# Output stage of the expert attention: fp32 output products replaced by three FP32R products of large and rest parts

## The chip, the cores and the metric

The kernel runs on all 8 cores of one Trainium2 chip. Each core computes one half of one of four batches. The metric is device microseconds of the slowest core. The engines are called here TensorE (PE), VectorE (DVE), ScalarE (ACT), GpSimd (POOL) and SyncE (SP).

## The reference, cut to what matters

Two layers, each an attention-like part and a feed-forward-like part around a residual stream `x` of 1024 tokens by 128. Layer 0 has a state-space scan and then an attention with value and output experts; layer 1 has a plain attention and a mixture of experts. The part changed here is the last line of the expert attention (8 heads of 64, 8 experts a head, one expert chosen per token and head):

```
gates = sigmoid(x @ w_gate);  sel = argmax(gates);  gm = one_hot(sel) * gates
values = einsum('bhne,ehdk,bnd->bhnk', gm, value_experts, x)
out = softmax(causal(q k^T * SCALE)) @ values
out = einsum('bhne,ehkd,bhnk->bhnd', gm, output_experts, out)
return out.sum(axis=1)
```

## The kernel before, in words

Each engine has a program of its own, written out in order, and waits on counting semaphores. `Steps` names the counts: `.step("w3")` increments, `wait_ge(*x.upto("w3"))` waits. The engines' queues run strictly in the order written.

The expert attention (`att_pe`, `att_act`, `att_pool`, `att_dve` with `moe` true) has four rounds of two heads. In a round TensorE makes scores of 16 steps `s0` to `s15`, ScalarE takes their exponentials `e0` to `e15`, GpSimd (in the last round also VectorE, for odd steps, line 1847) adds them up for the row sums (line 1743), TensorE weighs the values (line 1518). At the end of a round come the row sums on TensorE (line 1530), ln and exp on ScalarE (lines 1643, 1648), and VectorE's division of `O` (line 1827). `O[:, r]` is 128 (two heads of 64) by 1024 tokens in fp32.

Then comes the output stage, the subject here. `OUT_STEPS` lists (round r, expert e), with e = -1 for the gate. For e = -1 TensorE spreads the gate of each token over the 64 rows of each head (line 1560, fp32, `gwide` by `gT`), and VectorE multiplies `O[:, r]` by it in place. For e of 0 to 7 TensorE spreads the 0/1 choice of expert e (line 1562, bf16, `wide` by `hotT`) into a pair of PSUM banks, VectorE multiplies `O[:, r]` by it into `masked` (line 1866), and TensorE multiplies the result by the output expert `wo_e[:, r % 2, e]` in fp32 (line 1573), adding into banks 0 and 1 over all 32 (r, e). Each line stands for two instructions of 512 tokens; an fp32 product is recorded as two passes. `wo_e` holds the weights of two rounds; SyncE loads rounds 2 and 3 (line 1153) when the products of round 0 and 1 are over. TensorE makes the selection of step n, then the product of step n - 1; selections take turns in two pairs of banks, masked products in two buffers.

After the last product VectorE adds the gated result to the residual stream (line 1754), and the layer norm of the next layer begins (lines 439 and on), whose output the next attention's projections need. The next attention's weights are rounded by ScalarE (`round_weights`) and GpSimd (`rest_of_weights`) as soon as their DMA has landed, during the output stage.

An FP32R product of three parts is used elsewhere already: `product_of_parts` (lines 643 to 645) multiplies large by large, large by rest and rest by large; ScalarE's copy to an FP32R tile makes the large part, a subtraction of it the rest (lines 1590 and 1598 for the value weights).

Of the kernel before, what the change touches and what calls it, by code (L numbers as in the profile page):

```python
# [13 lines left out]
F32 = mybir.dt.float32  # L14
# [9 lines left out]
T = 1024  # L24
# [83 lines left out]
def adaln_kernel(nc, A, out, parts_dram):  # L108
# [5 lines left out]
    with ctx:  # L114
# [33 lines left out]
        def packed(name):  # L148
# [92 lines left out]
        cv.at = place  # L241
        poT = cv.take(8, P)
        wo_at = place
        wo_e = cv.take(2, NE, P)

        at_KA, at_QA = (arena_at + 4 * cv.at + 4 * n * 4 * T for n in range(2))
# [6 lines left out]
        masked = cv.take(2, T)  # L253
        cv.at = place
        Pq = cv.take(2, 2, T)
        cv.at = place
        vtmp1 = cv.take(2, NE, HD)
# [25 lines left out]
            nc.alloc_sbuf_tensor_at(n, [P, 2, 2, m], F32R, offset=o)[:]  # L283
            for n, m, o in (("wqk_hi", 2 * HD, hi_at), ("wqk_lo", 2 * HD, arena_at),
                            ("wv_hi", NE * HD, hi_at + 4 * 8 * HD), ("wv_lo", NE * HD, arena_at + 4 * 8 * HD)))
        wqk_both = wqk.rearrange("d a h s k -> d a h (s k)")
        wv_both = wv.rearrange("d a h e k -> d a h (e k)")

# [858 lines left out]
        def outputs_sp(sp):  # L1147

            for r in range(mo.n):
                sp.wait_ge(*sf_dve.upto("x1"))  # L1150
                if r >= 2:
                    sp.wait_ge(*mf_pe.upto(f"o{OUT_STEPS.index((r - 2, NE - 1))}"))
# [182 lines left out]
        class Attention:  # L1335
# [41 lines left out]
            def added(self, u, r):  # L1377
# [7 lines left out]
        NOUT = len(OUT_STEPS)  # L1385
        mf_pe = steps("mf_pe", sum([[f"g{n}"] * (n < NOUT) + [f"o{n - 1}"] * (n > 0 and OUT_STEPS[n - 1][1] >= 0)
                                    for n in range(NOUT + 1)], []))
        mf_dve = steps("mf_dve", [f"w{n}" for n in range(NOUT)] + ["x0", "x1"])
        af_pe = steps("af_pe", ["out"])
        af_dve = steps("af_dve", ["x0", "x1"])  # L1390

# [12 lines left out]
        def att_pe(pe, moe):  # L1404
# [143 lines left out]
            if moe:  # L1548

                pe.wait_ge(*S.s_act.upto("e15", 3))  # L1550
                pe.wait_ge(*gt_pool.upto("best"))
                for n in range(NOUT + 1):
                    if n < NOUT:
                        r, e = OUT_STEPS[n]
                        if n >= 2:
                            pe.wait_ge(*mf_dve.upto(f"w{n - 2}"))
                        for i, t in enumerate((slice(0, HALF), slice(HALF, T))):
                            o = bank(2 + 2 * (n % 2) + i)
# [5 lines left out]
                    if n > 0 and OUT_STEPS[n - 1][1] >= 0:  # L1564
                        r, e = OUT_STEPS[n - 1]
                        if e == 0:
                            pe.wait_ge(wo_dma[r % 2], (r // 2 + 1) * 16)
                        if n == 2:
                            pe.wait_ge(*S.s_act.upto("o", 3))
                            pe.wait_ge(*S.t_act.upto("ln", 3))  # L1570
                        pe.wait_ge(*mf_dve.upto(f"w{n - 1}"))
                        for i in range(2):
                            last = mm(bank(i), wo_e[:, r % 2, e, :], v2(masked[:, e % 2, :])[i], start=(n == 2), stop=(n == NOUT),  # L1573
                                      skip_group_check=True)
# [38 lines left out]
        def att_act(act, moe):  # L1613
# [36 lines left out]
            def body(r, p, par, behind):  # L1650

                for u in range(2 * NT):
# [25 lines left out]

            att_rounds(act, S, maxima, body, end, moe and (lambda: turn_act(act)))
            if moe:  # L1680
                for r in range(2):
                    round_weights(act, at, r)

        def att_pool(pool, moe):
# [60 lines left out]

            att_rounds(pool, S, maxima, body, tail)
            if moe:
                for r in range(2):
                    rest_of_weights(pool, at, r)

# [6 lines left out]
        def att_dve(dve, moe):  # L1757
# [93 lines left out]
            if moe:  # L1851

                dve.wait_ge(*S.added(14, 3))
                dve.wait_ge(*S.added(15, 3))
                for n, (r, e) in enumerate(OUT_STEPS):
                    o = O[:, bass.ts(r, 1)].rearrange("k a t -> k (a t)")
                    dve.wait_ge(*mf_pe.upto(f"g{n}"))
                    if e < 0:
                        dve.wait_ge(*S.t_dve.upto("n", r))
                    if e == 0:  # L1860
                        dve.wait_ge(*mf_dve.upto(f"w{n - 1}"))
                    if e >= 0 and n >= 3:
                        before = n - 2 if e >= 2 else n - 3
                        if OUT_STEPS[before][1] >= 0:
                            dve.wait_ge(*mf_pe.upto(f"o{before}"))
                    dve.tensor_tensor(o if e < 0 else masked[:, e % 2, :], o, bank(2 + 2 * (n % 2), 2), ALU.mult  # L1866
                                      ).then_inc(*mf_dve.step(f"w{n}"))
                dve.wait_ge(*mf_pe.upto(f"o{NOUT - 1}"))
# [758 lines left out]
```

## Time and profile before

| | |
|---|---|
| Median of 3 runs | 1368.68 us (1368.22 to 1369.15) |
| The profiled execution | 1368.31 us; span of its slowest core, core 4, 1366.8 us |
| Spans of the 8 cores | 1361.7 to 1366.8 us; granted clock of TensorE 0.925 to 0.930 of full |
| Busy in the span | TensorE 85%, VectorE 66%, ScalarE 48%, GpSimd 44% |
| Output stage of the expert attention, core 4 | 708.8 to 805.1 us |

The span runs from the first instruction to the last. "Idle before" names the time in which an engine waited and what ended it. A granted clock of 1.00 is 2.4 GHz, of 0.50 it is 1.2 GHz. All times below are of core 4.

### The profile page before, as it was taken

Reading aid. Unit: us, or ns where it says so; the run is one execution under the profiler, and the core shown is the slowest. Engines: PE = TensorE matmul, PEld = TensorE weight load, DVE = VectorE, ACT = ScalarE, POOL = GpSimd, SP = SyncE. Lnnn points to the kernel's source line nnn. Section 1 sums busy time; section 2 is a strip of 40 time slices with the busy share of each in tenths; the row PEclk is TensorE's granted clock in tenths of the full one; section 3 lists DMA queues with packets and bytes.
Section 4 is the critical chain, followed back from the end, with each engine's and each line's share of the span. In section 5 each row is a group of like instructions: output and inputs, shape, how many; then the busy total and the mean of one; then the engine's idle time right before and its main releaser. Section 6 shows DMA issues by size and latency. Waiting matters only on the chain.

```text
span 1366.8 us, 20986 instructions; the slowest of 8 cores (1361.7 to 1366.8 us)
## 1 busy us (share of the span) xinstructions
PE 1165.7 (85%) x6008; PEld 664.2 (49%) x6008; DVE 906.1 (66%) x1346; ACT 662.8 (48%) x889; POOL 597.8 (44%) x493
## 2 busy tenths in 40 slices
PE   5769999989998647989989977999999996798767
PEld 2546767666666434555543334555555542122123
DVE  3878888888785368878864446667677634677222
ACT  3446666665655332355330024666666633276623
POOL 7746565655553234866830002666666660000000
PEclk9779999999999768999999998999999998599969
DMA  5000000000000100000000000000000020000000
GB/s 170 14 1 3 3 3 3 3 3 4 3 3 2 39 1 1 21 27 25 1 1 16 28 15 6 7 7 7 7 7 1 1 76 0 1 1 1 1 0 8
DMA packets 8747, 17.80 MB, mean 13 GB/s; under 512 B 3200, under 2 KB 5120, under 8 KB 8096
## 3 DMA queue, kind: packets, MB, share of 16 engines
q1 hardware_dynamic: 8640, 16.47, 3.9%
q8 instruction: 55, 0.90, 0.3%
q14 instruction: 52, 0.43, 0.1%
HBM read 15.81 MB, written 0.66 MB: 12 GB/s over the span
## 4 chain that ended last, share of the span: by engine, by line
PE 56%; DVE 17%; ACT 14%; issue 11%; POOL 1%; DVEq 1%; ACTq 0%; POOLq 0%
PE PS L1518 6%; PE PS L1573 5%; PE PS L1464 4%; PE PS L1485 4%; PE PS L1486 3%; DVE arena L1808 2%; PE PS L2046 2%; PE PS L2068 2%; PE PS L643 2%; PE PS L2032 2%; PE PS L1530 2%; DVE arena L2181 2%; PE PS L722 2%; PE PS L645 2%; PE PS L644 2%
## 5 line engine op out<-in xcount | busy, mean ns | idle before, releaser
L1743 POOL TENSOR_TENSOR arena<-arena 128x896 f32<-128x896 f32 (+6 forms) x154 | 201.1, 1321 | 60.9 <-ACT arena L1663 60.2
L1663 ACT ACTIVATE arena<-PS 128x1024 f32<-128x1024 f32 (+3 forms) x192 | 124.5, 650 | 196.6 <-PE PS L1489 97.3
L1808 DVE TENSOR_REDUCE arena<-PS 128x1 f32<-128x512 f32 (+3 forms) x288 | 150.6, 552 | 71.9 <-PE PS L1467 40.7
L1485 PE MATMUL PS<-QA,KA 128*128 128x512 f32 (+3 forms) x288 | 118.7, 413 | 2.7 <-DVE QB L1776 2.5
L1518 PE MATMUL PS<-arena 128*64 128x512 f32 (+3 forms) x576 | 114.0, 502 | 0.5 <-issue 0.3
L1464 PE MATMUL PS<-KA,QA 128*128 128x512 f32 (+3 forms) x288 | 101.8, 403 | 9.9 <-ACT QA L1634 7.1
L1739 POOL TENSOR_TENSOR arena<-arena,one_col 128x1024 f32<-128x1024 f32 x22 | 41.3, 1893 | 151.2 <-ACT arena L1663 88.3
L2181 DVE TENSOR_REDUCE arena<-PS 128x1 f32<-128x512 f32 x128 | 82.5, 686 | 27.5 <-PE PS L2046 26.7
L1486 PE MATMUL PS<-QB,KB 72*128 72x512 f32 (+3 forms) x288 | 100.7, 351 | 0.0
L1464 PEld LDWEIGHTS PS<-KA,QA 128*128 128x128 f32 x288 | 54.4, 198 | 56.9 <-issue 52.8
L1074 DVE TENSOR_TENSOR arena<-PS,arena 128x512 f32<-128x512 f32 x64 | 44.1, 689 | 55.1 <-PE PS L722 42.4
L1995 POOL TENSOR_TENSOR arena<-arena 128x512 f32<-128x512 f32 x4 | 5.1, 1274 | 172.2 <-ACT arena L2117 172.2
L2136 ACT ACTIVATE arena<-PS 128x1024 f32<-128x1024 f32 x64 | 64.4, 1023 | 26.8 <-PE PS L2057 26.6
L722 PE MATMUL PS<-arena 128*128 128x256 f32 x256 | 70.8, 399 | 7.2 <-ACT arena L907 4.2
L1866 DVE TENSOR_TENSOR arena<-arena,PS 128x1024 f32<-128x1024 f32 x36 | 43.6, 1220 | 46.6 <-PE PS L1562 38.7
L897 ACT ACTIVATE arena<-PS 128x512 f32<-128x512 f32 x64 | 38.1, 595 | 71.6 <-PE PS L710 58.0
L1485 PEld LDWEIGHTS PS<-QA,KA 128*128 128x128 f32 x288 | 57.5, 200 | 25.1 <-issue 23.1
L1573 PE MATMUL PS<-arena 128*128 128x512 f32 x128 | 66.1, 642 | 4.2 <-DVE arena L1866 4.2
L2046 PE MATMUL PS<-arena,scan_w 64*128 64x512 bf16 x128 | 47.9, 433 | 17.4 <-DVE arena L2181 17.2
L1086 DVE SCALAR_TENSOR_TENSOR arena<-arena,PS 64x64 f32<-64x64 f32 x192 | 53.8, 280 | 11.9 <-DVE arena L1086 0.5
L555 POOL TENSOR_TENSOR arena<-arena 128x1024 f32<-128x1024 f32 x16 | 38.0, 2373 | 52.7 <-DVE arena L1053 52.7
L1486 PEld LDWEIGHTS PS<-QB,KB 72*128 72x128 f32 x288 | 55.8, 194 | 2.3
(347 smaller groups left out, 2828.2 us busy)
## 6 DMA issues: line engine op xcount, KB each, us to landing
scan_w<-in_proj SPq DMA_DIRECT2D x3, 1024.0 KB, 13.7
arena<-in_moe_v SPq DMA_DIRECT2D x4, 512.0 KB, 4.7
arena<-in_moe_out SPq DMA_DIRECT2D x4, 512.0 KB, 4.6
scan_w<-in_ffn_experts SPq DMA_DIRECT2D x1, 2048.0 KB, 11.2
scan_w<-in_scan_out SPq DMA_DIRECT2D x1, 1024.0 KB, 18.7
arena<-in_att_qk SPq DMA_DIRECT2D x8, 128.0 KB, 2.1
arena<-in_mod SPq DMA_DIRECT2D x1, 768.0 KB, 7.5
xT<-in_x SPq DMA_DIRECT2D x1, 512.0 KB, 4.3
```

Of the source, the lines that this page charges most:

```text
L722: last = mm(bank(5)[:, 2 * P * k:2 * P * k + 2 * P], Bro[par][:, P * c:P * c + P], Cblk[:, c].rearrange("n h t -> n (h t)"), start=True, s ...
L1464: last = mm(B[:, 0:k1 - k0], QA[:, par, h, P * i:P * i + P], KA[:, par, h, k0:k1], start=True, stop=not diag, skip_group_check=True)
L1485: mm(o, KA[:, par, h, P * j:P * j + P], QA[:, par, h, q0:q1], start=True, stop=False, skip_group_check=True)
L1486: last = mm(o, KB[0:KR, par, h, P * j:P * j + P], QB[0:KR, par, h, q0:q1], start=False, stop=not diag, skip_group_check=True)
L1518: last = mm(bank(i)[64 * h:64 * h + 64, q0 - HALF * i:q1 - HALF * i], V1[:, par, j, h, :], Pq[:, j % 2, h, q0:q1], start=(j == 0), stop=(j ...
L1573: last = mm(bank(i), wo_e[:, r % 2, e, :], v2(masked[:, e % 2, :])[i], start=(n == 2), stop=(n == NOUT), skip_group_check=True)
L1663: act.activation(Pq[:, j % 2, h, P * j:T], bank(2 + 2 * h, 2)[:, P * j:T], ACT.Exp).then_inc(*S.s_act.step(f"e{u}"))
L1743: pool.tensor_tensor(acc[:, h, P * j:T], acc[:, h, P * j:T], Pq[:, j % 2, h, P * j:T], ALU.add).then_inc(*S.s_pool.step(f"a{u}", r))
L1808: dve.tensor_reduce(dst, B[:, 0:n], AX.X, ALU.max).then_inc(*S.m_dve.step(name, r))
L2046: mm(bank(6 + h), Qs[g][a][row, P * i:P * i + P], v2(Ks[g][a])[f][row], start=True, stop=True, tile_position=(64 * h, 0)).then_inc(*fm_pe. ...
L2136: act.activation(P4[:, k % 2, 2 * a:2 * a + 2].rearrange("p a t -> p (a t)"), bank(2 + 2 * a, 2), ACT.Exp).then_inc(*fa_act.step(f"e{u}"))
L2181: dve.tensor_reduce(mhalf[:, 2 * a + h, f, i:i + 1], bank(6 + h), AX.X, ALU.max).then_inc(*fm_dve.step(f"x{a}{n}{h}"))
```

## The change

Each output product becomes three in FP32R: `wo_hi` by `m_hi`, `wo_lo` by `m_hi` and `wo_hi` by `m_lo`. ScalarE rounds the weights to `wo_hi` and GpSimd subtracts them for `wo_lo` (for rounds 0 and 1 during the last attention round, for 2 and 3 in the stage). `O[:, r]`, once gated, is rounded to `o_hi` by ScalarE and its rest `o_lo` made by VectorE (round 0) or GpSimd. VectorE multiplies `o_hi` by each selection. The rest part is multiplied by VectorE for experts 2, 5 and 7; for the others ScalarE copies the selection from PSUM to SBUF (`hots`) and GpSimd multiplies (`LO_POOL`). The gate of round r + 1 is moved between experts 3 and 4 of round r. There are three pairs of banks for selections, three buffers for each part, and the product lags the selection by two steps instead of one. The new tiles lie in memory that the attention has done with (KA, QA, QB, Pq). The diff, with the new tiles' places and the changed waits of unchanged helpers left out:

```diff
-        OUT_STEPS = [(r, e) for r in range(mo.n) for e in range(-1, NE)]
+        OUT_STEPS = [(0, -1)]
+        for _r in range(mo.n):
+            OUT_STEPS += [(_r, e) for e in range(4)] + [(_r + 1, -1)] * (_r + 1 < mo.n) + [(_r, e) for e in range(4, NE)]
+        NOUT, LAG = len(OUT_STEPS), 2
+        EXPERTS = [n for n, (_, e) in enumerate(OUT_STEPS) if e >= 0]
+        LO_POOL = [n for n in EXPERTS if OUT_STEPS[n][1] not in (2, 5, 7)]
...
     (att_pe)
-                for n in range(NOUT + 1):
+                for n in range(NOUT + LAG):
                     if n < NOUT:
                         r, e = OUT_STEPS[n]
-                        if n >= 2:
-                            pe.wait_ge(*mf_dve.upto(f"w{n - 2}"))
+                        if n == 2:
+                            pe.wait_ge(*mf_dve.upto("w0"))
+                        if n >= 3:
+                            pe.wait_ge(*mf_dve.upto(f"w{n - 3}"))
+                            if n - 3 in LO_POOL:
+                                pe.wait_ge(*mf_act.upto(f"c{n - 3}"))
+                            elif n - 3 in EXPERTS:
+                                pe.wait_ge(*mf_dve.upto(f"l{n - 3}"))
...
+                    n -= LAG
+                    if n in EXPERTS:
...
+                        turn = EXPERTS.index(n) % 3
+                        pe.wait_ge(*mf_dve.upto(f"w{n}"))
+                        for w in (wo_hi, wo_lo):
+                            for i in range(2):
+                                mm(bank(i), w[:, r % 2, e, :], v2(m_hi[:, turn])[i], ...)
+                        pe.wait_ge(*small_part(n))
                         for i in range(2):
-                            last = mm(bank(i), wo_e[:, r % 2, e, :], v2(masked[:, e % 2, :])[i], ...)
-                        last.then_inc(*mf_pe.step(f"o{n - 1}"))
+                            last = mm(bank(i), wo_hi[:, r % 2, e, :], v2(m_lo[turn])[i], ...)
+                        last.then_inc(*mf_pe.step(f"o{n}"))
...
+        def output_weights(act, r):
+            act.wait_ge(wo_dma[r % 2], (r // 2 + 1) * 16)
+            act.activation(wo_hi[:, r % 2], wo_e[:, r % 2], ACT.Copy).then_inc(*wo_act.step("hi"))
+        def rest_of_output_weights(pool, r):
+            pool.wait_ge(*wo_act.upto("hi", r))
+            pool.tensor_tensor(wo_lo[:, r % 2], wo_e[:, r % 2], wo_hi[:, r % 2].bitcast(F32), ALU.subtract
+                               ).then_inc(*wo_pool.step("lo"))
...
     (att_act, body, behind the exponential of step u)
+                    if moe and p == 3 and u in (8, 11):
+                        act.wait_ge(*S.s_pe.upto("s15", 2))
+                        output_weights(act, u // 11)
...
     (att_act, ahead of round_weights)
+                for n, (r, e) in enumerate(OUT_STEPS):
+                    if e < 0:
+                        act.wait_ge(*mf_dve.upto(f"w{n}"))
...
+                        act.activation(o_hi[:, r % 2], O[:, r], ACT.Copy).then_inc(*mf_act.step(f"h{r}"))
+                    elif n in LO_POOL:
+                        at_n = LO_POOL.index(n)
+                        act.wait_ge(*mf_pe.upto(f"g{n}"))
+                        if at_n >= 3:
+                            act.wait_ge(*mf_pool.upto(f"l{LO_POOL[at_n - 3]}"))
+                        act.activation(hots[:, at_n % 3], bank(2 + 2 * (n % 3), 2), ACT.Copy).then_inc(*mf_act.step(f"c{n}"))
+                    if e == 4 and 1 <= r < 3:
+                        output_weights(act, r + 1)
...
     (att_pool, body, behind the add of step u)
+                    if moe and p == 3 and u in (9, 13):
+                        rest_of_output_weights(pool, u // 13)
...
     (att_pool, ahead of rest_of_weights)
+                for n, (r, e) in enumerate(OUT_STEPS):
+                    if e < 0 and r:
+                        pool.wait_ge(*mf_act.upto(f"h{r}"))
...
+                        pool.tensor_tensor(o_lo[:, r % 2], O[:, r], o_hi[:, r % 2].bitcast(F32), ALU.subtract
+                                           ).then_inc(*mf_pool.step(f"q{r}"))
+                    elif n in LO_POOL:
...
+                        pool.wait_ge(*mf_act.upto(f"c{n}"))
+                        pool.tensor_tensor(m_lo[turn % 3], o_lo[:, r % 2], hots[:, at_n % 3], ALU.mult).then_inc(*mf_pool.step(f"l{n}"))
+                    if e == 4 and 1 <= r < 3:
+                        rest_of_output_weights(pool, r + 1)
...
     (att_dve)
+                    if e < 0:
                         dve.wait_ge(*S.t_dve.upto("n", r))
+                        dve.tensor_tensor(O[:, r], O[:, r], hot, ALU.mult).then_inc(*mf_dve.step(f"w{n}"))
+                        if r == 0:
+                            dve.wait_ge(*mf_act.upto("h0"))
+                            dve.tensor_tensor(o_lo[:, 0], O[:, 0], o_hi[:, 0].bitcast(F32), ALU.subtract).then_inc(*mf_dve.step("q0"))
+                        continue
...
+                    if n in LO_POOL:
+                        dve.wait_ge(*mf_act.upto(f"c{n}"))
+                    dve.tensor_tensor(m_hi[:, turn % 3], o_hi[:, r % 2].bitcast(F32), hot, ALU.mult).then_inc(*mf_dve.step(f"w{n}"))
+                    if n not in LO_POOL:
+                        dve.wait_ge(*rest_of_o(r))
+                        dve.tensor_tensor(m_lo[turn % 3], o_lo[:, r % 2], hot, ALU.mult).then_inc(*mf_dve.step(f"l{n}"))
```

## Rows read from the trace of the kernel before

**Rows 1.** The page, part 1: busy us, share of the span, instructions.
```profile
PE 1165.7 (85%) x6008; PEld 664.2 (49%) x6008; DVE 906.1 (66%) x1346; ACT 662.8 (48%) x889; POOL 597.8 (44%) x493
```
**Rows 2.** Table by stretches: busy us (instructions) of each engine, granted clock, DMA share, GB/s.
```profile
712.00:715.00 3.00, 1.01 (x2) 0.13 (x2) 2.90 (x4) 0.00 (x0) 0.00 (x0) 0.50 0.00 0
719.00:737.00 18.00, 18.00 (x43) 5.96 (x42) 8.55 (x7) 0.00 (x0) 0.00 (x0) 1.00 0.00 1
762.30:766.00 3.70, 3.69 (x5) 1.08 (x6) 1.00 (x1) 0.83 (x2) 0.75 (x2) 0.55 0.47 144
785.00:787.00 2.00, 0.82 (x3) 0.30 (x2) 1.79 (x2) 0.00 (x0) 0.00 (x0) 1.00 0.00 0
```
**Rows 3.** Groups by shape, 700 to 820 us: busy us, mean ns | idle before.
```profile
L1573 PE MATMUL PS<-arena 128*128 128x512 f32 x128 | 66.1, 642 | 4.2 <-DVE arena L1866 4.2
L1866 DVE TENSOR_TENSOR arena<-arena,PS 128x1024 f32<-128x1024 f32 x36 | 43.6, 1220 | 46.6 <-PE PS L1562 38.7 <-PE PS L1560 7.8
...
L1562 PE MATMUL PS<-arena 64*128 64x512 bf16 x64 | 19.4, 392 | 2.5 <-DVE arena L1866 2.5
L1560 PE MATMUL PS<-arena 8*128 8x512 f32 x16 | 7.9, 613 | 0.0
```
**Rows 4.** Order of time in the output stage: start us, us, engine, line, operation.
```profile
721.06 0.60 PE L1562 MATMUL PS<-arena 64*128 64x512 bf16 x2
...
721.59 1.98 PE L1573 MATMUL PS<-arena 128*128 128x512 f32 x4
...
723.51 0.60 PE L1562 MATMUL PS<-arena 64*128 64x512 bf16 x2
...
805.06 1.41 DVE L1754 SCALAR_TENSOR_TENSOR xT<-PS,mod,xT 128x512 f32<-128x512 f32 x2 [2.35 <-PE PS L1573]
```
**Rows 5.** Order of time at the stage's start.
```profile
710.12 1.06 ACT L1648 ACTIVATE arena<-arena 128x1024 f32<-128x1024 f32 x1
...
712.49 3.69 DVE L1866 TENSOR_TENSOR arena<-arena,PS 128x1024 f32<-128x1024 f32 x3
...
715.17 3.51 PE L1573 MATMUL PS<-arena 128*128 128x512 f32 x4 [0.31 <-DVE arena L1866]
```
**Rows 6.** Order of time on TensorE, FP32R products at the full clock.
```profile
630.50 0.47 PE L643 MATMUL PS<-h_hi,wqk_hi 128*128 128x512 f32 x1 [0.41 <-POOL wv_lo L1598]
630.81 0.39 PE L644 MATMUL PS<-h_lo,wqk_hi 128*128 128x512 f32 x1
631.04 0.39 PE L645 MATMUL PS<-h_hi,wqk_lo 128*128 128x512 f32 x1
```
**Rows 7.** Order of time, FP32R products at half clock.
```profile
817.03 0.63 PE L643 MATMUL PS<-h_hi,wqk_hi 128*128 128x512 f32 x1
...
817.46 0.63 PE L644 MATMUL PS<-h_lo,wqk_hi 128*128 128x512 f32 x1
```
**Rows 8.** GpSimd operations of 128 x 1024 by source line: ns min/median/max, first and last start.
```profile
L1598 POOL TENSOR_TENSOR wv_lo<-arena,wv_hi x4: 2343/2370/2374, 473.9 to 627.8; 128x1024 fp32r<-128x1024 f32 x4
...
L1739 POOL TENSOR_TENSOR arena<-arena,one_col x22: 1892/1893/1896, 533.4 to 1093.7; 128x1024 f32<-128x1024 f32 x22
```
**Rows 9.** VectorE line 1818 by source, and two engines in order of time.
```profile
L1818 DVE TENSOR_TENSOR arena<-PS,arena x64: 673/691/694, 489.0 to 698.0; 128x512 f32<-128x512 f32 x64
...
691.34 1.22 DVE L1827 TENSOR_TENSOR arena<-arena 128x1024 f32<-128x1024 f32 x1
...
691.45 1.43 POOL L1716 TENSOR_TENSOR arena<-arena 128x128 f32<-128x128 f32 x1
```
**Rows 10.** Order of time at the end of the last attention round.
```profile
701.61 1.00 POOL L1743 TENSOR_TENSOR arena<-arena 128x384 f32<-128x384 f32 x1 [1.34 <-ACT arena L1663]
...
703.22 0.72 POOL L1743 TENSOR_TENSOR arena<-arena 128x256 f32<-128x256 f32 x1 [0.61 <-ACT arena L1663]
...
704.72 0.45 POOL L1743 TENSOR_TENSOR arena<-arena 128x128 f32<-128x128 f32 x1 [0.77 <-ACT arena L1663]
...
706.91 1.94 PE L1530 MATMUL PS<-arena,ones_f 128*64 128x512 f32 x8 [1.26 <-ACT arena L1672]
```

More of the change, by code:

```diff
@@ L243, in adaln_kernel @@
         wo_at = place
+        wo_e_at = cv.at
         wo_e = cv.take(2, NE, P)
@@ L252, in adaln_kernel @@
         place = cv.at
-        masked = cv.take(2, T)
-        cv.at = place
+        at_Pq = arena_at + 4 * place
         Pq = cv.take(2, 2, T)
@@ L1151, in outputs_sp @@
                 if r >= 2:
-                    sp.wait_ge(*mf_pe.upto(f"o{OUT_STEPS.index((r - 2, NE - 1))}"))
+                    sp.wait_ge(*mf_pe.upto(f"o{out_step(r - 2, NE - 1)}"))
                 sp.dma_start(wo_e[:, r % 2], A["moe_out"][r]).then_inc(wo_dma[r % 2], 16)
@@ L1382, in adaln_kernel, with out_step, small_part, rest_of_o @@
         po_dma, wo_dma = sem("po_dma"), [sem(f"wo_dma{par}") for par in range(2)]
-        OUT_STEPS = [(r, e) for r in range(mo.n) for e in range(-1, NE)]
[L1385 to L1388, printed above, removed]
+        OUT_STEPS = [(0, -1)]
[4 more added lines that the diff above has]
+        LO_POOL = [n for n in EXPERTS if OUT_STEPS[n][1] not in (2, 5, 7)]
+        def out_step(r, e):
+            return OUT_STEPS.index((r, e))
+        mf_pe = steps("mf_pe", sum([[f"g{n}"] * (n < NOUT) + [f"o{n - LAG}"] * (n - LAG in EXPERTS) for n in range(NOUT + LAG)], []))
+        mf_dve = steps("mf_dve", sum([[f"w{n}"] + [f"q{r}"] * (e < 0 and r == 0) + [f"l{n}"] * (n in EXPERTS and n not in LO_POOL)
+                                      for n, (r, e) in enumerate(OUT_STEPS)], []) + ["x0", "x1"])
+        mf_act = steps("mf_act", sum([[f"h{r}"] * (e < 0) + [f"c{n}"] * (n in LO_POOL) for n, (r, e) in enumerate(OUT_STEPS)], []))
+        mf_pool = steps("mf_pool", sum([[f"q{r}"] * (e < 0 and r > 0) + [f"l{n}"] * (n in LO_POOL)
+                                        for n, (r, e) in enumerate(OUT_STEPS)], []))
+        wo_act, wo_pool = steps("wo_act", ["hi"]), steps("wo_pool", ["lo"])
+        def small_part(n):
+            return (mf_pool if n in LO_POOL else mf_dve).upto(f"l{n}")
+        def rest_of_o(r):
+            return (mf_pool if r else mf_dve).upto(f"q{r}")
         af_pe = steps("af_pe", ["out"])
@@ L1563, in att_pe @@
                         last.then_inc(*mf_pe.step(f"g{n}"))
-                    if n > 0 and OUT_STEPS[n - 1][1] >= 0:
-                        r, e = OUT_STEPS[n - 1]
+                    n -= LAG
+                    if n in EXPERTS:
+                        r, e = OUT_STEPS[n]
                         if e == 0:
-                            pe.wait_ge(wo_dma[r % 2], (r // 2 + 1) * 16)
-                        if n == 2:
+                            pe.wait_ge(*wo_pool.upto("lo", r))
+                        if n == EXPERTS[0]:
                             pe.wait_ge(*S.s_act.upto("o", 3))
                             pe.wait_ge(*S.t_act.upto("ln", 3))
-                        pe.wait_ge(*mf_dve.upto(f"w{n - 1}"))
+                        turn = EXPERTS.index(n) % 3
+                        pe.wait_ge(*mf_dve.upto(f"w{n}"))
+                        for w in (wo_hi, wo_lo):
+                            for i in range(2):
+                                mm(bank(i), w[:, r % 2, e, :], v2(m_hi[:, turn])[i], start=(n == EXPERTS[0] and w is wo_hi), stop=False,
+                                   skip_group_check=True)
+                        pe.wait_ge(*small_part(n))
                         for i in range(2):
-                            last = mm(bank(i), wo_e[:, r % 2, e, :], v2(masked[:, e % 2, :])[i], start=(n == 2), stop=(n == NOUT),
+                            last = mm(bank(i), wo_hi[:, r % 2, e, :], v2(m_lo[turn])[i], start=False, stop=(n == EXPERTS[-1]),
                                       skip_group_check=True)
-                        last.then_inc(*mf_pe.step(f"o{n - 1}"))
+                        last.then_inc(*mf_pe.step(f"o{n}"))
             else:
@@ L1855, in att_dve @@
                 for n, (r, e) in enumerate(OUT_STEPS):
-                    o = O[:, bass.ts(r, 1)].rearrange("k a t -> k (a t)")
+                    hot = bank(2 + 2 * (n % 3), 2)
                     dve.wait_ge(*mf_pe.upto(f"g{n}"))
@@ L1859, in att_dve @@
                         dve.wait_ge(*S.t_dve.upto("n", r))
-                    if e == 0:
[L1861 to L1868, printed above, removed]
+                        dve.tensor_tensor(O[:, r], O[:, r], hot, ALU.mult).then_inc(*mf_dve.step(f"w{n}"))
[3 more added lines that the diff above has]
+                        continue
+                    turn = EXPERTS.index(n)
+                    if e == 0:
+                        dve.wait_ge(*mf_act.upto(f"h{r}"))
+                    if turn >= 3:
+                        dve.wait_ge(*mf_pe.upto(f"o{EXPERTS[turn - 3]}"))
+                    if n in LO_POOL:
[4 more added lines that the diff above has]
+                        dve.tensor_tensor(m_lo[turn % 3], o_lo[:, r % 2], hot, ALU.mult).then_inc(*mf_dve.step(f"l{n}"))
+                dve.wait_ge(*mf_pe.upto(f"o{EXPERTS[-1]}"))
                 add_gated(dve, 0, 5, mf_dve)
```

20 lines of the change are left out of this document (19 added, 1 removed).

## The prediction

> **What bounds the kernel now.** I read the page first: TensorE is busy 85% of the span, so a stage in which it is full is where matmul work is worth something [rows 1]. Then the table by stretches, for the output stage of the expert attention, 708.8 to 805.1 us: TensorE has no idle time in the body of a round, VectorE works under half of it, ScalarE and GpSimd do nothing at all [rows 2]. The groups by shape say of what the stage is made: 64 fp32 output products, recorded as 128 half passes, 64 selections in bf16 and 16 half passes of the gate product, against 36 VectorE products of 1.22 us [rows 3]. The order in time gives the beat. From selection to selection it is 2.45 us (721.06 to 723.51): a selection (0.54 us) and two output products in four passes (1.91 us) [rows 4]. A check of the reading: 32 x 2.45 + 4 x 1.91 (the gate products) = 86.0 us; less the gate product and two selections made ahead (3.0), plus 1.6 for a first product at half clock (3.51 instead of 1.91), plus 3.9 of waits at the three round changes (4.2 in [rows 3], less 0.31 at the start), plus 1.7 for the second stretch at half clock, is 90.2; from 715.17 to VectorE's next work at 805.06 it is 89.9 [rows 2 to 5]. So the stage is bound by TensorE's own passes, and what shortens them shortens the kernel, since the layer norm that follows waits for VectorE's residual add behind the last product [rows 4].
>
> **What each edit costs.** The parts go by engine.
>
> TensorE: two fp32 products become six FP32R products of 512 columns. Such products stand elsewhere in the trace, large and rest parts too: their starts are 0.23 us apart at the full clock, 0.31 behind the first after a change of kind [rows 6]. Six are 0.31 + 5 x 0.23 = 1.46 us; with the selection 2.00 a step, against 2.45: 0.45 x 32 = 14.4 us saved. If each began a run of its own (0.31 twice) it would be 2.6 less; at half clock they are 0.43 apart [rows 7]. A third pair of banks for selections lets one more be made ahead of the first product: 0.5 saved.
>
> VectorE: 32 products with the large part, 12 with the rest part (experts 2, 5, 7), 4 gate products and one subtraction are 49 x 1.22 = 60 us, under TensorE's 32 x 2.00 + 4 x 1.91 = 71.6. They hide, in sum. The operands (one in SBUF, one in PSUM, FP32R out) are those of products that take 1.22 us, and 0.69 at half the columns [rows 3, 9].
>
> GpSimd: 20 products with the rest part, 3 subtractions and 2 rests of weights, all 128 x 1024 with two full operands: 2.37 us as in the rest of the value weights; 1.89 where one operand is a repeated column [rows 8]. I take 2.37, whose operands are the same: 25 x 2.37 plus handovers of 0.08 = 61 us. It hides in sum too, but not in order, see below. ScalarE: 20 copies, 4 roundings and 2 weight copies of about 1.06 us each [rows 5], 28 us, hidden.
>
> The start: today the first masked product follows the gated O at once. Now gated O (712.49 + 1.23) must be rounded by ScalarE (1.06), then VectorE subtracts (1.22) and only then makes the first large part (1.22), each with a handover of about 0.14, which is what lies between VectorE's end at 715.03 and TensorE's start [rows 5]. The first product starts at 713.7 + 1.06 + 1.22 + 1.22 + 0.4 = 717.6 instead of 715.17: 2.5 us lost, and 0.3 more because the half clock, which the rows give to 712 to 719 after the idle stretch, falls on more work [rows 2].
>
> Round changes: GpSimd gets the subtraction of the next round's O between experts 3 and 4. From the end of the gate product: VectorE 1.22, ScalarE's rounding 1.06, GpSimd's subtraction 2.37 and its next rest product 2.37, handovers 0.7: 7.7 us until expert 4's last two products may run. TensorE has before them the products of expert 3 and of its like in the queue (2 x 1.46), three selections more (1.6) and the first four of that step (1.0): 5.5. It waits 2.2 us, in each of three changes. The rests of the weights for rounds 2 and 3 stand right behind and cost another 0.9 each by the same counting. Together 8.4 against today's 3.9: 4.5 lost. Today's second half-clock stretch may not recur: 1.7 back [rows 2].
>
> Ahead of the stage, in the last attention round: ScalarE copies two weight blocks (1.06 each) between exponentials, and GpSimd takes two rests (2.37 each) behind its adds of key blocks 4 and 6; queued behind them are its last adds, for which the row sums of TensorE at 706.91 wait [rows 10]. GpSimd's last add ends at 705.17 now, 1.7 us before the row sums, and its last three adds have 1.34, 0.61 and 0.77 us of idle time before them, 2.7 together [rows 10]. 4.7 us of work less 2.7 and 1.7 leaves 0.3 if every gap could be used; the last one (0.77) can't, because the second rest stands behind the add in front of it, and the copies hold up the last exponentials: 1.1 us. Bounds: 0.3 (only ScalarE's part shows) and 2.5 (VectorE's adds, which read SBUF twice, block each other with GpSimd, as one GpSimd add of 128 columns did that took 1.43 us beside such a VectorE product [rows 9], in place of the 0.45 of [rows 10]). I take 1.1.
>
> The weights' copies wait for DMAs that landed long before (rounds 0 and 1) or four steps ago (2, 3): nothing. The next layer's weight roundings now stand behind the loops of ScalarE and GpSimd, and those end before TensorE's last product: nothing; without that cover two of a quarter of the columns would cost about 0.6 us each (2.37 / 4) ahead of the next projections.
>
> Sum: 14.4 + 0.5 - 2.5 - 0.3 - 4.5 + 1.7 - 1.1 = 8.2 us. I take off 0.9 for an even chance that the clock falls once more at a 2.2 us wait (1.8 a time), leaving 7.3. The profiled execution took 1368.31 us, 0.37 under the median of the three: 1361.0 by it, 1361.4 by the median.
>
> **Where the skill bears on it.** VectorE products with a PSUM operand kept to 0.673 to 0.694 us whatever GpSimd did, and a GpSimd add beside a VectorE product with two SBUF operands was held up by 1 us [rows 9]. By the Trainium skill, "SBUF — State Buffer" (the terms), VectorE and GpSimd arbitrate for one port pair, held for the whole instruction while "the loser fully blocks"; the same page's text binds it to VectorE operations with two SBUF inputs or in a two-port mode. By that rule the trace agrees, and the sum stays as it stands, since GpSimd has nothing to do in VectorE's one subtraction of this stage; only a port held by every VectorE product would change it, and that is the fourth rival.
>
> **The rivals.**
> *Matmul bound throughout.* GpSimd at 1.89 us, or more overlap at the changes than I count: waits fall by 4.6 us and the start by little. Saves 10 to 15: 1354 to 1358. For it: three selection buffers. Against it: the two-operand rows [rows 8].
> *The clock.* Waits of 2 us at three changes, each followed by 3.7 us at half clock as after 762 us now [rows 2]: 3 x 1.8 = 5.4 off: saves 2 to 3: 1366. Against it: a similar wait at 785 was not followed by one.
> *GpSimd is the bound.* At 3.0 us for an operation its 25 take 77 us from 716.4 on, when it gets the first copy, and each middle round 21.6 us (7 of them) against TensorE's 17.9 (8 x 2.00 + 1.91): 6.3 us more of waits for the two, and 1.3 more at each change. That eats the saving; from about 3.1 nothing is left: 1369. Against it: no execution of the weights' rest is above 2.374 [rows 8].
> *Slower: the two engines exclude each other.* If every VectorE product held the port against GpSimd, 60 + 61 = 121 us of work would stand in line where the stage has 93 from 712 to 805: 28 us slower, 1396. It decides from about a fifth of that overlap on (7.3 of the 35 us between the two sums). Against it [rows 9]. The Trainium skill, "GPSIMD Engine Reference" (key points), names contention only for two SBUF inputs or a two-port mode.
> *Slower: the half clock stays on.* From the first product at 718.7 TensorE has 32 x 6 + 28 x 2 products of 0.43 us and three gate products of 3.4 us: 117 us, to 836, 31 later than now: 1399. It needs TensorE starved for most of the stage; I count 8 us of waits in 85.
> *No effect* cannot be: the passes are replaced.
>
> **How the numbers follow.** Forecast 0.50, matmul bound 0.15, clock 0.15, GpSimd bound or a costlier join in the last round 0.12, exclusion 0.04, clock held 0.04. The range: below, the matmul-bound case with its best start, 1353.5; above, the edge where GpSimd takes 3 us, 1369. A measurement of this kernel can tell about 0.2%, 2.7 us, from no change. Faster: 0.50 + 0.15 + 0.12 of the clock's = 0.77. Within: the rest of the clock case and two thirds of the GpSimd case, 0.11. Slower: 0.12.
>
> **What would show it.** Output products in 192 records, 0.23 apart; a step of 2.0 us inside a round; TensorE waiting about 2 us for GpSimd at experts 4; the first product near 718.7; GpSimd's products at 2.37; the full clock from about 722 on; last products near 798. The prediction is wrong if GpSimd's products come out near 3, if the granted clock stays at half, or if the row sums ahead of the stage move by over 2.5 us.

## The result, and the profile after

The change made the kernel no faster: 1370.65 us median (20 runs, 1368.33 to 1408.36) against 1368.45 of the kernel before (20 runs beside it), a ratio of 1.0015 with a 95% interval of 1.0008 to 1.0022. That is 0.15% slower, within the 0.2% named as no change, and outside the range of the forecast. The profiled execution has a span of 1369.7 us on core 7, its slowest. The highest values of both are executions with one die at a lower clock, which the ratios here leave out.

The groups by shape of the kernel after, core 7, 700 to 820 us (they answer to [rows 3, 8]; count, then busy us, mean ns of one, and idle us before with what ended it):

```profile
L1836 POOL TENSOR_TENSOR m_lo<-o_lo,hots 128x1024 fp32r<-128x1024 f32 x20 | 47.4, 2379 | 30.8 <-ACT hots L1750 19.2 <-DVE o_lo L1954 11.4
L1963 DVE TENSOR_TENSOR m_hi<-o_hi,PS 128x1024 fp32r<-128x1024 f32 x32 | 38.2, 1218 | 29.2 <-ACT hots L1750 22.9 <-PE PS L1599 5.2 <-PE PS L1617 1.1
L1613 PE MATMUL PS<-m_hi,wo_hi 128*128 128x512 f32 x64 | 26.3, 496 | 2.6 <-DVE m_hi L1963 2.6
L1617 PE MATMUL PS<-m_lo,wo_hi 128*128 128x512 f32 x64 | 23.3, 449 | 4.5 <-POOL m_lo L1836 4.5
...
L1613 PE MATMUL PS<-m_hi,wo_lo 128*128 128x512 f32 x64 | 21.6, 422 | 0.0
```

The operations of the stage cost what was taken for them: GpSimd's products 2.38 us with VectorE busy beside them, VectorE's 1.22. TensorE waited 4.5 us for GpSimd's rest parts and 2.6 for VectorE's large parts, little in a stage of 97 us. So within the stage neither GpSimd's speed nor a port ate the gain. The Trainium skill, "SBUF — State Buffer" (the text on the shared port), puts the exclusion of the two engines on VectorE operations with two inputs in SBUF or in a two-port mode; the stage's products on VectorE have one input in PSUM, and the trace agrees: GpSimd's 2.379 us beside them is no more than the 2.37 of [rows 8]. Ahead of the stage, where VectorE has two inputs in SBUF, the engines did hold each other up; see the rows of the start below.

The order of time on TensorE of the kernel after, core 7, behind the first round change, at half clock, and later, at the full one (start us, length us, engine, line, operation, in brackets the idle time before and what ended it):

```profile
735.84 1.19 PE L1617 MATMUL PS<-m_lo,wo_hi 128*128 128x512 f32 x2 [1.45 <-POOL m_lo L1836]
736.96 1.03 PE L1599 MATMUL PS<-arena 64*128 64x512 bf16 x2
737.92 1.22 PE L1613 MATMUL PS<-m_hi,wo_hi 128*128 128x512 f32 x2
738.94 1.05 PE L1613 MATMUL PS<-m_hi,wo_lo 128*128 128x512 f32 x2
739.79 1.05 PE L1617 MATMUL PS<-m_lo,wo_hi 128*128 128x512 f32 x2
740.78 1.03 PE L1599 MATMUL PS<-arena 64*128 64x512 bf16 x2
...
745.69 0.60 PE L1599 MATMUL PS<-arena 64*128 64x512 bf16 x2
746.22 0.72 PE L1613 MATMUL PS<-m_hi,wo_hi 128*128 128x512 f32 x2
746.78 0.62 PE L1613 MATMUL PS<-m_hi,wo_lo 128*128 128x512 f32 x2
747.23 0.61 PE L1617 MATMUL PS<-m_lo,wo_hi 128*128 128x512 f32 x2
747.78 0.60 PE L1599 MATMUL PS<-arena 64*128 64x512 bf16 x2
```

A step at the full clock is 745.69 to 747.78, 2.10 us (against 2.45 in [rows 4]). But the products of the round change are 1.05 and 1.19 us long for a pair instead of 0.62, and a step there takes 3.8 us (736.96 to 740.78). The table by stretches of the kernel after shows why, first core 7 (columns as in [rows 2]: the stretch, its length, busy us and instructions of PE, PEld, DVE, ACT and POOL, then the granted clock, DMA share and GB/s):

```profile
720.00:725.00 5.00, 4.50 (x10) 2.55 (x11) 3.75 (x4) 0.54 (x1) 4.13 (x2) 0.50 0.00 0
735.00:740.00 5.00, 4.16 (x9) 2.32 (x10) 3.29 (x4) 0.00 (x0) 3.02 (x2) 0.55 0.00 0
740.00:745.00 5.00, 5.00 (x16) 2.38 (x16) 1.75 (x2) 1.70 (x2) 1.86 (x1) 0.77 0.00 0
745.00:750.00 5.00, 5.00 (x21) 2.73 (x20) 3.48 (x3) 1.38 (x2) 3.18 (x3) 1.00 0.34 105
760.00:765.00 5.00, 5.00 (x12) 2.07 (x10) 2.44 (x3) 0.00 (x0) 4.01 (x2) 0.50 0.01 3
785.00:790.00 5.00, 5.00 (x12) 2.65 (x11) 2.35 (x2) 0.57 (x1) 2.81 (x2) 0.50 0.00 0
```

The same table on core 5, the stretches behind two changes and the one fall:

```profile
732.00:737.00 5.00, 3.96 (x15) 2.16 (x16) 4.02 (x4) 0.45 (x1) 3.23 (x2) 1.00 0.00 0
...
752.00:757.00 5.00, 3.49 (x14) 1.57 (x12) 4.16 (x5) 0.12 (x1) 5.00 (x3) 1.00 0.02 3
...
777.00:782.00 5.00, 5.00 (x15) 2.38 (x13) 2.94 (x3) 1.03 (x1) 3.64 (x3) 0.66 0.00 0
```

On core 7 the granted clock is at half for 6.8 us behind each of the three changes (4.5 us of the stretch at 0.55 and 2.3 us of the one at 0.77, for the first) and at the start up to 725. On core 5 the waits at the changes are the same, 1.46 and 1.51 us for GpSimd (3.96 and 3.49 us busy in 5), and behind the first two the clock stays at 1.00. It falls once, at 777, 1.9 us after the third wait ended, and for 3.4 us. From the first product to the residual add core 7 takes 88.3 us and core 5 81.4. Six cores are like core 7, all of them at all three changes (88.2 to 88.4), two like core 5 (81.4 and 80.9); the time is that of the slowest. In GHz: 0.50 is the level of 1.2, 1.00 that of 2.4.

The start of the stage in the order of time, kernel after, core 7 (these rows answer to [rows 5, 10]):

```profile
700.47 7.26 DVE L1938 TENSOR_TENSOR arena<-arena 128x512 f32<-128x512 f32 x4 [0.59 <-ACT arena L1718]
...
705.06 2.52 POOL L1637 TENSOR_TENSOR wo_lo<-arena,wo_hi 128x1024 fp32r<-128x1024 f32 x1
...
705.94 1.02 ACT L1730 ACTIVATE arena<-PS 128x1024 f32<-128x1024 f32 x1 [0.93 <-PE PS L1549]
707.55 0.50 POOL L1817 TENSOR_TENSOR arena<-arena 128x128 f32<-128x128 f32 x1
...
708.40 3.50 PE L1561 MATMUL PS<-arena,ones_f 128*64 128x512 f32 x8 [2.56 <-POOL arena L1817]
...
711.83 1.98 PE L1597 MATMUL PS<-arena 8*128 8x512 f32 x4
...
720.50 1.19 PE L1613 MATMUL PS<-m_hi,wo_hi 128*128 128x512 f32 x2 [1.75 <-DVE m_hi L1963]
```

GpSimd's last add stands behind the second rest of the weights, ends at 708.05, and the row sums begin at 708.40, 1.3 us later after a wait of 2.56 in place of 1.26. They also run at half clock, 3.50 us instead of 1.94. Counted from ScalarE's last copy of O (705.74 before, 705.94 after), the gate product comes 2.85 us later than before.

VectorE's last four adds (the first row), which have both inputs in SBUF, fill 7.26 us beside GpSimd's two rests; in the kernel before they took 1.11, 1.06, 0.67 and 0.33 us. The shortest of them by the groups by shape, first after (core 7, 699 to 709 us), then before (core 4, 699 to 706 us):

```profile
L1938 DVE TENSOR_TENSOR arena<-arena 128x128 f32<-128x128 f32 x1 | 2.2, 2244 | 0.1
...
L1847 DVE TENSOR_TENSOR arena<-arena 128x128 f32<-128x128 f32 x1 | 0.3, 332 | 0.8 <-ACT arena L1663 0.8
```

So the two engines did exclude each other here, which the prediction had as its bound of 2.5 us. VectorE ends at 707.73, 0.3 us before GpSimd. GpSimd is busy without a gap from 700.31 to 708.05, 7.7 us, for two rests and three adds that add up to 6.9 by [rows 8, 10]: by this estimate 0.8 of the 1.3 us is exclusion, and the rest is the queue.

### The profile page after: what moved, and what is told of

It reads as the page before. It is cut to its first block, busy times and chain, and to the rows that moved or that the text cites. A ratio compares the mean times of both kernels' runs of the same rounds, so it can differ in the third digit from the quotient of the medians.

```text
span 1369.7 us, 21375 instructions; the slowest of 8 cores (1356.8 to 1369.7 us)
## 1 busy us (share of the span) xinstructions
PE 1163.2 (85%) x6072; PEld 679.9 (50%) x6072; DVE 924.4 (67%) x1359; ACT 691.4 (50%) x917; POOL 662.0 (48%) x520
## 4 chain that ended last, share of the span: by engine, by line
PE 55%; DVE 17%; ACT 15%; issue 12%; POOL 1%; DVEq 0%; ACTq 0%; POOLq 0%
PE PS L1549 6%; PE PS L1495 4%; PE PS L1516 4%; PE PS L1517 3%; DVE arena L1899 2%; PE PS L1613 2%; PE PS L2145 2%; PE PS L2167 2%; PE PS L652 2%; PE PS L2131 2%; PE PS L1561 2%; DVE arena L2280 2%; PE PS L731 2%; PE PS L654 2%; PE PS L653 2%
## 5 line engine op out<-in xcount | busy, mean ns | idle before, releaser
L2235 ACT ACTIVATE arena<-PS 128x1024 f32<-128x1024 f32 x64 | 64.6, 1024 | 26.7 <-PE PS L2156 26.5
L2145 PE MATMUL PS<-arena,scan_w 64*128 64x512 bf16 x128 | 47.6, 428 | 18.1 <-DVE arena L2280 17.9
L1836 POOL TENSOR_TENSOR m_lo<-o_lo,hots 128x1024 fp32r<-128x1024 f32 x20 | 47.4, 2379 | 30.8 <-ACT hots L1750 19.2
L1963 DVE TENSOR_TENSOR m_hi<-o_hi,PS 128x1024 fp32r<-128x1024 f32 x32 | 38.2, 1218 | 29.2 <-ACT hots L1750 22.9
```

Of the source, the lines that this page charges most:

```text
L2145: mm(bank(6 + h), Qs[g][a][row, P * i:P * i + P], v2(Ks[g][a])[f][row], start=True, stop=True, tile_position=(64 * h, 0)).then_inc(*fm_pe. ...
L2235: act.activation(P4[:, k % 2, 2 * a:2 * a + 2].rearrange("p a t -> p (a t)"), bank(2 + 2 * a, 2), ACT.Exp).then_inc(*fa_act.step(f"e{u}"))
```

## The experiments

For each kernel the table has the time from the start of the gate product to the residual add, worked out from the first start of those two lines on each core of the profiled execution, and the ratio to executions of the kernel before that ran beside it. They ran in three sessions, whose medians of the kernel before are 1367.4 to 1369.0, so ratios are compared here rather than medians.

| kernel | gate product to residual add, us | median, us | ratio (95% interval) |
|---|---|---|---|
| before | 95.3 to 96.3 | 1368.45 | 1 |
| after | 96.9 to 97.0 on six cores, 89.8 and 90.0 on two | 1370.65 | 1.0015 (1.0008 to 1.0022) |
| e1_fill | 88.9 to 89.3 | 1361.54 | 0.9954 (0.9941 to 0.9967) |
| e2_rests | 94.5 to 95.0 on three, 89.6 to 90.0 on five | 1363.78 | 0.9971 (0.9958 to 0.9985) |
| e3_four | 85.3 to 85.5 | 1359.42 | 0.9940 (0.9919 to 0.9961) |
| e4_both | 85.0 to 85.2 | 1360.70 | 0.9945 (0.9925 to 0.9965) |
| e5_warm | 84.9 to 85.9 | 1358.33 | 0.9931 (0.9912 to 0.9950) |
| e6_one_wait | 89.3 to 90.9 | 1362.15 (one run) | |
| e7_warm_full | 84.1 on one, 87.0 to 88.9 | 1360.29 | 0.9936 (0.9909 to 0.9964) |
| b1_wait | 94.2 to 95.0 | 1368.23 | 0.9992 (0.9978 to 1.0007) |
| b2_wait | 97.3 to 97.5 on six, 99.7, 102.8 | 1374.63 | 1.0026 (0.9989 to 1.0063) |

**e1_fill: TensorE kept busy where it waits.**

```diff
                                 last = mm(o, wide[:, r, e], hotT[:, t], start=True, stop=True)
+                                if e == 6 and r < 3:
+                                    for _ in range(3):
+                                        last = mm(o, wide[:, r, e], hotT[:, t], start=True, stop=True)
```

> The changed kernel, with three extra repeats of expert 6's selection (six bf16 products of 512 columns) in rounds 0 to 2, placed right ahead of the point where TensorE waits for GpSimd at a round change. GpSimd is as late as before; only TensorE's idle time is filled. Theory A (the half clock that follows the 1.5 us wait ate the gain, 3.2 us each, three times): granted clock 1.00 through the round changes on all cores, first to last product 88 -> about 79 to 81 us, time 6 to 10 us under the changed kernel, 1361 to 1364. Theory B (GpSimd's lateness is itself the cost): no change, 1370.6, as it is just as late. Theory C (the half clock comes from the load of the FP32R products and not from idleness): the half clock stays, time 1370 to 1373.

The table by stretches of this kernel, core 4, behind the three changes:

```profile
732.00:737.00 5.00, 4.53 (x18) 2.24 (x16) 4.30 (x5) 1.03 (x1) 4.02 (x2) 1.00 0.00 0
755.00:760.00 5.00, 4.77 (x19) 2.33 (x18) 3.52 (x4) 1.03 (x1) 4.87 (x3) 1.00 0.02 5
...
778.00:783.00 5.00, 4.81 (x19) 2.52 (x18) 2.92 (x3) 2.03 (x2) 4.85 (x3) 1.00 0.00 0
```

The clock is at 1.00 behind all three changes, on all eight cores, and the kernel is 0.46% faster than before; against the kernel after, by the two ratios, that is 0.61% or 8.4 us, though it does more work and GpSimd is as late. It is theory A, near its middle. B (the lateness itself) and C (the load) both fall: the FP32R products run at the full clock once the gap ahead of them is filled (waits of about 0.5 us are left). The stretch of half clock behind a wait was the larger cost, not the wait.

**e2_rests: the weights' rests behind the last adds.**

```diff
-                    if moe and p == 3 and u in (9, 13):
-                        rest_of_output_weights(pool, u // 13)
...
             att_rounds(pool, S, maxima, body, tail)
             if moe:
+                for r in range(2):
+                    rest_of_output_weights(pool, r)
```

> The changed kernel, with GpSimd's two rests of the output weights of rounds 0 and 1 moved from between the last round's adds to behind them, where GpSimd is idle for 11 us. Theory A: the row sums come 1.3 us earlier and keep the full clock (1.6 us more), gate product 2.9 us earlier, 3 us off the time (1367.7), with the half clock at the round changes staying. Rival: the row sums wait for something else (the ScalarE copies), then under 1 us off.

The order of time of this kernel, core 0:

```profile
703.60 1.02 ACT L1730 ACTIVATE arena<-PS 128x1024 f32<-128x1024 f32 x1 [0.93 <-PE PS L1549]
...
704.76 1.94 PE L1561 MATMUL PS<-arena,ones_f 128*64 128x512 f32 x8 [1.26 <-ACT arena L1730]
...
706.63 1.98 PE L1597 MATMUL PS<-arena 8*128 8x512 f32 x4
```

The row sums are back at a wait of 1.26 and at 1.94 us, and on this core the gate product is 3.0 us (706.63) behind the copy of O (703.60), as before the change. VectorE's last four adds are back at 0.69, 0.86, 0.67 and 0.33 us. By the ratios the gain against the kernel after is 0.44%, 6.0 us, more than the 3 expected. Five cores came through the first two round changes at the full clock, with 3.4 us of half clock behind the third alone; but the slowest core decides, and the other three, too, had less of it: 3.4, 3.4 and 6.8 us behind the changes instead of three times 6.8. From the copy of O to the residual add these three take 97.6 to 98.0 us against 102.8 of the six slow cores of the kernel after, 5 us less. ScalarE's copies, which stayed, did not matter.

**e3_four: the wait taken away.**

```diff
-        LO_POOL = [n for n in EXPERTS if OUT_STEPS[n][1] not in (2, 5, 7)]
+        LO_POOL = [n for n in EXPERTS if OUT_STEPS[n][1] not in (2, 4, 7)]
...
-                    if e == 4 and 1 <= r < 3:
+                    if e == 6 and 1 <= r < 3:
     (both weight helpers, on ScalarE and on GpSimd)
```

> The changed kernel, with the rest product of expert 4 on VectorE and that of expert 5 on GpSimd (experts 2, 4, 7 instead of 2, 5, 7), and the later rounds' weight rests two experts later. Takes GpSimd's subtraction out of the path at the round changes. Theory A: waits at a change fall from 1.8 to under 0.6 us, no half clock after them: 5.4 - 1.8 + 9.6 = about 12 to 13 us off on most cores, time 1358. Theory B (the lateness alone): 3 to 5 us off, 1366. Rival: VectorE, now with two products right at the change, is late instead, and nothing is gained.

TensorE's waits in this kernel, core 7, 705 to 810 us, in its output products (waiting for what, total us, times, longest):

```profile
PE PS L1613 <- DVE m_hi L1963: 1.8, 1, 1.8
...
PE PS L1617 <- POOL m_lo L1836: 0.4, 2, 0.2
```

TensorE waits 0.4 us in all for rest parts instead of 4.5, VectorE is not late, and no core has a half clock behind a change. From gate product to residual add it is 85.4 on core 7, 11.5 us less than on the six cores of the kernel after; by the ratios the time fell by 0.75%, 10.3 us. Theory A's 12 to 13 is a little high.

**e4_both: the two together.** Its edits are those of the last two.

> Both edits (the rests behind the last adds, experts 2, 4, 7 on VectorE). Theory A: the sum of the two, 15 to 16 us under the changed kernel: 1355, so about 13 us under the kernel before. If the two gains overlap (half clock at the start remains): 1358.

The profiled execution took 1356.28 us, against the 1355 expected, and the cores' spans in it are 1347.6 to 1354.7. But that execution is the fastest of its seven, the median is 1360.70, above both forecasts, and the ratio's interval overlaps that of e3_four: that the second edit's 3 us add up is seen in the trace (the gate product 3.0 us behind the copy of O in place of 5.8) and not in the ratio.

**b1_wait, b2_wait: a longer wait in the fp32 kernel.** Both are the kernel before, with one more VectorE product of 1.22 us at rounds 1 to 3.

```diff
     (b1_wait, ahead of the gate product of O)
+                        if r:
+                            dve.tensor_tensor(rs, acc[:, 0], acc[:, 0], ALU.mult)
     (b2_wait, the same behind the arrival of expert 0's selection)
```

> The kernel BEFORE the change, all products still fp32, with one extra VectorE product of 1.22 us ahead of the gate product of rounds 1 to 3, so that TensorE waits about 2.4 instead of 1.2 us at each round change. Theory A (idleness of 2 us or so at a change brings the half clock, whatever the products are): granted clock falls at the changes on part or all of the cores, each costing 1.2 + about 3 us: 5 to 13 us slower, 1372 to 1380. Theory C (the half clock belongs to the FP32R stage): only the waits show, 3.7 us slower, 1371, clock at 1.00 in the changes on all cores.

The edit did not do what it was for: VectorE had 1.3 us of idle time of its own at that place, the product fell into it, and TensorE's wait came out at 0.2 + 0.8 us at each change, shorter than before (1.18, 1.53 and 1.18 us). Yet it bears on the question. In the kernel before, the 1.53 us wait of the second change was followed by 3.4 us of half clock on six of the eight cores; here, at 0.8 us, no core has half clock behind any change. By the ratio the time was that of the kernel before.

> The kernel BEFORE the change, fp32 products, with the extra VectorE product of 1.22 us now between the arrival of expert 0's selection and its masking in rounds 1 to 3 (the first try put it into VectorE's own idle time and TensorE's wait stayed at 1.0 us). TensorE's wait at a round change grows from 1.2 to 2.4 us. Theory A: the half clock follows the wait on most cores, at up to three changes, 1.2 + 1.5 to 3 us each: 6 to 12 us slower, 1375 to 1381. Theory C (the half clock belongs to the FP32R stage): 3.7 us slower, 1372.5, granted clock 1.00 behind the changes.

The order of time on TensorE of this kernel, core 7, groups of two output products (3.7 us is half clock, 1.98 the full one):

```profile
740.20 3.75 PE L1573 MATMUL PS<-arena 128*128 128x512 f32 x4 [2.25 <-DVE arena L1868]
...
747.99 1.98 PE L1573 MATMUL PS<-arena 128*128 128x512 f32 x4
...
766.81 3.63 PE L1573 MATMUL PS<-arena 128*128 128x512 f32 x4 [2.25 <-DVE arena L1868]
```

With a wait of 2.25 us the half clock comes in the fp32 kernel too, behind two changes on core 7 and one on core 3, and not on the other six. So it does not belong to the FP32R products (C falls a second time); the second change of the kernel before, on six cores, says the same. But a wait of 2.25 us brought it at 3 of 24 places (three changes on eight cores), fewer than the 6 of 24 of the kernel before with waits of 1.2 to 1.5 us, so a longer wait is not more likely to bring it. The time does not decide between the theories: the median is 6.2 us above that of the kernel before, as A said, the ratio of 1.0026 is 3.6 us, as C said, and its interval holds 1.

**e5_warm, e7_warm_full: the start.** To e4_both they add selections into the free banks 0 and 1 while TensorE waits: 6 and 4 in the first, 12 and 8 in the second.

```diff
                         if n == 2:
+                            pe.wait_ge(*S.s_act.upto("o", 3))
+                            pe.wait_ge(*S.t_act.upto("ln", 3))
+                            for i in range(6):
+                                mm(bank(i % 2), wide[:, 0, 0], hotT[:, 0:HALF], start=True, stop=True, ...)
                             pe.wait_ge(*mf_dve.upto("w0"))
     (and four more ahead of the first product)
```

> The kernel of the last run (rests behind the last adds, experts 2, 4, 7 on VectorE) with ten selections of 512 columns written to the free banks 0 and 1 while TensorE waits at the stage's start, six ahead of the gated O and four ahead of the first product. Theory A: the first products run at the full clock, first to last product 76.4 -> 74 to 75 us, total 2 us under 4_both at like cores. Rival: the waits at the start are too long for the fill, the half clock stays until 5 us after the first product: no change.

> The kernel with both edits, with the two gaps at the stage's start filled wholly: twelve selections ahead of the gated O (2.6 us at the full clock; six left 1.3 us idle and the half clock came) and eight ahead of the first product. Theory A: the clock stays at 1.00 from the row sums to the last product, first to last product 76.4 -> 73 to 74 us, 2 to 3 us off, and the fastest version of all: 1355 to 1356. Rival: other idle stretches before (ScalarE's copy of O ahead of the row sums) bring the half clock anyway: no change against the version with six.

The order of time on TensorE of e7_warm_full, core 0:

```profile
705.75 1.94 PE L1561 MATMUL PS<-arena,ones_f 128*64 128x512 f32 x8 [1.27 <-ACT arena L1736]
707.62 1.98 PE L1601 MATMUL PS<-arena 8*128 8x512 f32 x4
709.53 0.60 PE L1603 MATMUL PS<-arena 64*128 64x512 bf16 x2
709.97 5.09 PE L1590 MATMUL PS<-arena 64*128 64x512 bf16 x12
714.86 1.91 PE L1603 MATMUL PS<-arena 64*128 64x512 bf16 x4
716.57 3.62 PE L1614 MATMUL PS<-arena 64*128 64x512 bf16 x8
720.12 1.22 PE L1619 MATMUL PS<-m_hi,wo_hi 128*128 128x512 f32 x2
```

Neither kept the clock up, but for one core of the second. With six it still fell on all cores; with the gaps wholly filled, TensorE busy in every microsecond from 706 on, it fell at 710.2 on core 0, and since the fill then ran at half clock too (5.09 us for twelve selections) it made the first product later. The median is 1360.29, where 1355 to 1356 was expected. Only core 2 kept the full clock, and had the shortest stage of all, 84.1 us. So filling idle time helped at the round changes and not here; what ran here ahead of the fall were row sums of 64 columns, the gate product of 8 rows and selections of 64 rows. What of that decides was not told apart. e5_warm has the best ratio, 0.9931, but its interval overlaps those of e3_four and e4_both.

**e6_one_wait: where a step's 0.1 us lies.** It is e4_both with `pe.wait_ge(*small_part(n))` moved ahead of all six products.

> The kernel with both edits, with the wait for the rest part put ahead of all six products of a step instead of ahead of the last two. If that wait is what makes a step 2.10 us instead of the 2.00 I worked out, steps inside a round fall to 2.00 and the last product comes up to 3 us earlier, less what GpSimd's lateness then costs; if the 0.1 lies in the change between bf16 selections and FP32R products, the step stays at 2.10.

The order of time on TensorE of this kernel, core 7:

```profile
766.22 0.73 PE L1614 MATMUL PS<-m_hi,wo_hi 128*128 128x512 f32 x2
...
768.34 0.73 PE L1614 MATMUL PS<-m_hi,wo_hi 128*128 128x512 f32 x2
```

Its row of the waits, 700 to 800 us (total us, times, longest):

```profile
PE PS L1614 <- POOL m_lo L1836: 8.8, 12, 3.2
```

Steps without a wait still take 2.12 us (766.22 to 768.34). The 0.1 is not the wait's; it lies where bf16 selections and FP32R products follow one another (the last steps of the stage, which have no selection, take 1.36 us). Waiting for the rest part earlier costs 8.8 us of waits and makes the stage 4 to 6 us longer by the table (one execution), which shows what the split order of the six products is worth.

## Why the prediction was wrong

The working is compared with core 7 of the kernel after against core 4 of the kernel before, from the first product to the residual add where nothing else is said.

*TensorE's passes: right in kind, 3.2 us too high.* A step takes 2.10 us, not 2.00: 11.2 us saved, not 14.4. The switch between kinds was counted once a step (0.31 for 0.23) and comes at both ends of the six products.

*The engines beside it: right in the stage.* 2.38 for GpSimd, 1.22 for VectorE, no exclusion where VectorE reads PSUM, sums hidden.

*The start: right.* The first product is 8.7 us behind the gate product instead of 6.4, 2.3 us lost where 2.5 were forecast.

*Ahead of the stage: 1.1 forecast, 2.85 measured.* The wait for GpSimd's last add was sized well (1.3 us later), but by luck in part: VectorE's adds and GpSimd did exclude each other, which the 1.1 left out and only the bound of 2.5 had. That the row sums then run at half clock, 3.50 us for 1.94, was not seen.

*The waits at the round changes: too high.* I had 8.4 us in all; they are three times 0.3 + 1.5, 5.4 us. The rests of the later rounds' weights cost nothing, on core 5 too, where TensorE runs at the full clock.

*The step that failed: the clock behind those waits.* "I take off 0.9 for an even chance that the clock falls once more at a 2.2 us wait (1.8 a time)". It fell at all three changes on six of eight cores and cost about 2.9 us a time: 88.3 us on core 7 against 81.4 on core 5, whose one fall at 777 is worth an estimated 1.7 (half of 3.4), makes 8.6 for three. Two errors are in it. The price came from the 3.7 us after 762 in [rows 2]; here half clock lasted 6.8 us each time. And the chance was judged from the rows of core 4 alone, where the metric is the slowest of eight, so that what happens on most cores happens to the time. The rival on the clock had this mechanism and a chance of 0.15, and its 1366 used the same price.

Put together: 11.2 + 0.5 + 1.7 (the second fall of the kernel before, as the new falls are all in the 8.6) - 2.85 - 2.3 - 0.3 - 1.5 (waits 5.4 against 3.9) - 8.6 = about 2.2 us lost. From the copy of O to the residual add the two profiles have 99.32 and 102.83 us, 3.5 lost; 1.3 us of that stay unexplained. Without the 8.6 the sum is a gain of 6.4. e1_fill, which takes away the half clock behind the changes, gains 6.3 against the kernel before by its ratio (0.46% of 1368; the interval is 4.5 to 8.1), and by the trace its cores take 93.9 to 95.1 us from the copy of O to the residual add, 4.2 to 5.4 less than the 99.32.

Of the signs the prediction named, the full clock comes at 725 on core 7 instead of 722, the first product at 720.50 instead of 718.7, and the waits at expert 4 are 1.5 us instead of 2. Its sign of the full clock from about 722 on failed behind all three of them. One sum of a rival is off as well: two rounds of 21.6 us for GpSimd against 17.9 are 7.4 us, not 6.3; the forecast does not use it.

## What to carry to other kernels

When a stage is bound by TensorE and a change shortens its work, look at the waits that remain: a wait of 1.5 us behind which the granted clock falls costs about 2.9 us more than itself here, and on eight cores the slowest one decides. Its length alone does not tell whether the clock will fall. Price every wait by the clock of the stretch behind it in the trace, and first move the late operation to another engine or another place in the order; where it can't be moved, harmless work in the gap can be worth its cost. Before adding work to an engine that "has idle time", look at what is queued behind the place where it goes, and at what the engine beside it reads.

## What the runs showed that was not expected

The same 1.5 us wait was followed at once by half clock on six cores at all three changes, and on two cores only by a short fall, 1.3 to 1.9 us behind the third wait; in e2_rests, where the stage begins 3 us earlier, three cores had it at all three changes and five only that short one. In the fp32 kernel 1.53 us brought it on six cores and 2.25 us on two. So the length of the wait alone does not decide. Why the changed kernel has it at all three changes on most cores, and the fp32 kernel seldom, stays open. The Trainium skill, "TensorE: Matmul & The Clock Gate" (Part 1), has the clock gate follow how busy TensorE has been over a window that runs free of the program, which would fit this spread; that it is the reason was not tried. The half clock also began while TensorE had been busy without a gap for over 4 us (e7_warm_full, core 0, 705.8 to 710.2) on products that use 8 or 64 rows of the array or 64 of its columns. And a fill of six selections at a round change kept the clock up on all cores, while one of up to twenty at the start kept it up on one.
